# A graph-network kernel: slots of the source edges by products of one-hots in place of a scatter through DRAM

## The chip, the cores and the metric

The kernel runs on one core of a Trainium2 chip. The metric is device time in microseconds of one execution. The times before are three runs with a median of 7560.26 us (7545.61 to 7593.15). The profile comes from an execution of its own.

## What is computed

Two graph layers, each followed by a layer norm, over 6250 nodes with 256 features and 106250 directed edges (with self loops). Only the first layer touches the change. Source nodes attend over hyperedges; the "hyperedge" of an edge is its target, clipped at 1250:

```python
xh = (x @ W).reshape(num_nodes, HEADS, OUT_CH)          # 6250 x 8 x 32
eh = (hyperedge_attr @ W).reshape(num_edges, HEADS, OUT_CH)   # 1250 rows
alpha = leaky_relu(sum(concat([xh[node], eh[edge]]) * att))   # per edge and head
alpha = softmax of alpha over the edges of a node
out_e = segment_sum(Binv[edge] * alpha * xh[node], edge)
out_n = segment_sum(Dinv[node] * alpha * out_e[edge], node)
x = layernorm(x + out_n)
```

The second layer (a graph convolution and a mixture of experts) and the final norm follow and are not changed.

## The kernel before

The program is a chain of phases. Each phase has one instruction stream per engine (written out by hand, with semaphores between the engines) and ends in a barrier of all engines, so that a phase lasts as long as its slowest engine.

The edges are needed sorted by source node in buckets of 128 nodes. `phase_rank` (L126) computes for each edge a slot: the slots form a table of 128 partitions by NT = 928 tiles, and an edge lies at one place (row, tile) of it; its payload are two numbers, the node within its bucket and its hyperedge. It does this twice, j = 0 by source (for the first layer), j = 1 by target. 832 columns (ECOL) of 128 edges each hold the edges as they come.

`phase_project` (L333) is the stage of the change. GpSimd runs `EdgeScatter` (L92) there: for each of 831 columns one indirect DMA writes the payloads of 128 edges to their slots in a DRAM table, `slots_by_source` (k.SS); two semaphores limit how many are under way. Beside it, and independent of it, the 49 tiles of x and the 10 tiles of hyperedge attributes are projected: SyncE loads a tile into one of two buffers (L375, L382), TensorE turns it (two transposes, L428), ScalarE copies it out of PSUM (L403), TensorE multiplies it by W (L439, two accumulating fp32 products, four passes), ScalarE copies the result (L406), and VectorE forms the attention logits for seven tiles at a time (a multiply and a sum, L468 and L469). At the end the logits of the hyperedges are transposed (L456) and stored.

`phase_count` (L479) loads the slots back from DRAM (L516) and counts edges per node and hyperedge: VectorE makes two one-hots for each of 928 tiles (L573, 128 wide; L574, 1251 wide), TensorE multiplies them into PSUM (L593). Meanwhile GpSimd scatters the target edges, by the same class, spread over this phase and the next. `phase_softmax` follows; `phase_messages_back` (L895) loads the source slots a second time (L953).

The order on each queue is the order in the code. TensorE takes its instructions in that order; a wait holds up all that stands behind it.

Of the kernel before, what the change touches and what calls it, by code (L numbers as in the profile page):

```python
# [5 lines left out]
F32 = mybir.dt.float32  # L6
# [8 lines left out]
P = 128  # L15
# [110 lines left out]
def phase_rank(nc, k):  # L126

    with ExitStack() as ctx:
# [28 lines left out]
        fill = sb("fill", [P, NT, 2], F32)  # L157
# [8 lines left out]
        s_fillr = sem("fill_ready")  # L166
        s_fill = sem("slots_prefilled")
# [19 lines left out]
        def _(sp):  # L187
# [4 lines left out]
            sp.wait_ge(s_fillr, 1)  # L192
            sp.dma_start(k.SS.rearrange("(p t) c -> p t c", p=P), fill[:, :, :]).then_inc(s_fill, 16)
# [6 lines left out]
        def _(pool):  # L200
            o = Order(pool, s_pool)
            pool.memset(fill[:, :, :], -1.0).then_inc(s_fillr, 1)
# [23 lines left out]
            pool.wait_ge(s_fill, 16)  # L226
# [35 lines left out]
        def _(dve):  # L262
# [4 lines left out]
            for j in range(2):  # L267
# [6 lines left out]
                o(dve.tensor_copy(k.pay[:, j, :, 0], keyi[:, 0, :]))  # L274
                if j == 0:
                    o(dve.tensor_scalar(k.pay[:, 0, :, 1], key[:, 1, :], float(HYPER), None, ALU.min))
                    dve.wait_ge(s_const, 8)
                else:
                    o(dve.tensor_copy(k.pay[:, 1, :, 1], key[:, 0, :]))
# [35 lines left out]
                slot = (k.slotS, k.slotD)[j]  # L315
# [4 lines left out]
                o(dve.scalar_tensor_tensor(slot[:, :], keyi[:, 0, :], float(NT), keyi[:, 1, :], ALU.mult, ALU.add))  # L320
# [12 lines left out]
def phase_project(nc, k):  # L333

    with ExitStack() as ctx:
        sb = lambda n, s, d: ctx.enter_context(nc.sbuf_tensor(n, s, d))
        ps = lambda n, s, d: ctx.enter_context(nc.psum_tensor(n, s, d))
        sem = k.sem
        W = sb("W", [P, 2, FEAT], F32)
# [5 lines left out]
        bTs = sb("bTs", [HEADS, HCH * P], F32)  # L345
        pT = ps("pT", [P, 2, 2, P], F32)
        pX = ps("pX", [P, 2, BANK], F32)
        pC = ps("pC", [P, BANK], F32)

        s_w = sem("w_loaded")  # L350
        s_x = [sem("x_loaded0"), sem("x_loaded1")]
# [5 lines left out]
        s_cp = sem("projection_copied")  # L357
        s_b = sem("b_ready")
# [8 lines left out]
        def _(sp):  # L367
            sp.dma_start(W[:, :, :], k.W.rearrange("(c p) n -> p c n", p=P)).then_inc(s_w, 16)
            sp.dma_start(attb[:, :, :], k.att[0, :, :].partition_broadcast(P)).then_inc(s_w, 16)
            sp.wait_ge(s_xz, 1)  # L370
            with sp.Fori(0, NTILE // 2) as i:
                for u in range(2):

                    sp.wait_ge(s_xfree, i * 2 + u + 1)
                    sp.dma_start(xin[:, u, :], k.x[bass.ds((i * 2 + u) * P, P), :]).then_inc(s_x[u], 16)  # L375
            sp.wait_ge(s_xfree, NTILE)
            sp.dma_start(xin[0:LAST, 0, :], k.x[(NTILE - 1) * P:NODES, :]).then_inc(s_x[0], 16)
            for c in range(HCH):
                t = NTILE + c
                rows = min(P, HYPER - c * P)  # L380
                sp.wait_ge(s_xfree, t + 1)
                sp.dma_start(xin[0:rows, t % 2, :], k.attr[c * P:c * P + rows, :]).then_inc(s_x[t % 2], 16)  # L382
                if rows < P:

                    sp.dma_start(xin[rows:rows + 1, t % 2, :], k.attr[HYPER - 1:HYPER, :]).then_inc(s_x[t % 2], 16)
# [3 lines left out]

        @block.gpsimd  # L390
        def _(pool):
            scatter = k.sources.on(pool)
            scatter.columns(0, ECOLS)
            scatter.finish()

        @block.scalar
        def _(act):
# [11 lines left out]
            with act.Fori(0, NTILE // 2) as i:  # L409
                for u in range(2):  # L410
                    project(i * 2 + u, u, row(i * 2 + u))
            project(NTILE - 1, 0, row(NTILE - 1))
            for c in range(HCH):
                project(NTILE + c, (NTILE + c) % 2, eh[:, c, :])
# [3 lines left out]
            act.activation(bTs[:, 2 * BANK:HCH * P], pX[0:HEADS, 1, 0:2 * P], ACT.Copy, scale=-1.0).then_inc(s_bTs, 1)  # L418

        @block.tensor  # L420
        def _(pe):
            pe.wait_ge(s_w, 32)
# [19 lines left out]
            with pe.Fori(0, NTILE // 2) as i:  # L442
                for u in range(2):
                    transpose(u, i * 16 + 16)
                    project(i * 2 + u, u)
# [1834 lines left out]
```

## Time and profile before

| | |
|---|---|
| profiled execution, device time | 7562.04 us |
| its span | 7560.2 us |
| instructions | 92644 |
| TensorE matmul / weight load | 50% / 33% busy |
| VectorE | 49% |
| ScalarE | 27% |
| GpSimd | 58% |
| mean granted TensorE clock | 0.731 of 2.4 GHz |

The shares are means over phases with quite different limits. What the change is worth has to be read from the phase that it touches, between the barriers at its two ends, and from the phases next to it that read or wrote the table in DRAM. The granted clock has two levels; 1.00 is 2.4 GHz and 0.50 is 1.2 GHz, and values between are means over a stretch.

### The profile page before, as it was taken

To read this page: it belongs to the slowest core of one execution; us is meant where nothing else is said; L and a number is where in the kernel's file an instruction comes from. 1 tells how busy PE (TensorE), PEld (TensorE's weight loads), DVE (VectorE), ACT (ScalarE), POOL (GpSimd) and SP (SyncE) were. 2 spreads that over 40 slices of the span, in tenths; PEclk is the share of its full clock that TensorE was granted. 3 is DMA by queue.
4 is the path that set the end of the run, shared out by engine and by line. 5 is a ranking of instruction groups with operands and counts; after the bars stand their busy time and mean duration, and the time that the engine had idled before them with its cause. 6 is when DMAs were issued, how large, how long until landed. Compare 5 with 4: busy or idle time off the path is not lost. (4 is left out here: it accounts for less than half of the span.)

```text
span 7560.2 us, 92644 instructions
## 1 busy us (share of the span) xinstructions
PE 3810.7 (50%) x19132; PEld 2483.9 (33%) x19132; DVE 3674.5 (49%) x7173; ACT 2072.0 (27%) x3823; POOL 4409.9 (58%) x4006
## 2 busy tenths in 40 slices
PE   6211110577743333336666656555555553688862
PEld 3100000233310000014444444444344432577741
DVE  8000000688889999975555555522222227111125
ACT  0000000233369999941111111200000001222212
POOL 1677777577745555547777777277777764111134
PEclk9555555899976666667777777777777765899985
DMA  0000000233320000024455445444444562688852
GB/s 10 15 9 8 8 8 1 58 85 85 82 85 28 28 28 29 30 46 90 90 91 90 90 90 88 105 142 142 141 141 140 187 123 94 214 262 259 262 169 67
DMA packets 390251, 703.02 MB, mean 93 GB/s; under 512 B 103864, under 2 KB 248766, under 8 KB 381984
## 3 DMA queue, kind: packets, MB, share of 16 engines
q0 software_dynamic: 166464, 327.16, 20.6%
q1 hardware_dynamic: 216512, 343.08, 13.7%
q10 hardware_dynamic: 7200, 32.03, 1.1%
q14 instruction: 57, 0.47, 0.0%
q8 instruction: 18, 0.29, 0.0%
HBM read 513.06 MB, written 188.94 MB: 93 GB/s over the span
## 5 line engine op out<-in xcount | busy, mean ns | idle before, releaser
L109 POOL DMA_INDIRECT slots_by_target<-pay,target_slot x831 | 964.1, 1160 | 660.7 <-PE OE L890 427.4
L968 POOL DMA_INDIRECT rowsS<-hyperedge_rows,idxS x928 | 1049.8, 1131 | 392.3 <-issue 251.4
L1425 POOL DMA_INDIRECT rows<-h_table,idxT x928 | 968.7, 1044 | 466.6 <-issue 262.4
L109 POOL DMA_INDIRECT slots_by_source<-pay,source_slot x831 | 880.4, 1059 | 435.9 <-issue 435.9
L1447 PE MATMUL pm<-rows,ohT 128*128 128x257 f32 x1856 | 633.9, 503 | 472.8 <-issue 222.7
L890 PE MATMUL OE<-Pb,xs 128*32 128x512 f32 (+1 forms) x2352 | 410.3, 862 | 737.7 <-DVE xs L754 504.7
L593 PE MATMUL running<-onehot_edge,onehot_node 128*128 128x512 bf16 (+1 forms) x2784 | 568.6, 353 | 226.8 <-DVE onehot_edge L574 66.2
L1447 PEld LDWEIGHTS pm<-rows,ohT 128*128 128x128 f32 x1856 | 457.3, 256 | 633.8 <-issue 546.0
L1021 PE MATMUL pmS<-rowsS,ohS 128*128 128x256 f32 x1856 | 626.6, 497 | 50.1 <-DVE rowsS L1142 27.6
L1500 DVE TENSOR_TENSOR ohT<-iota,edgesT 128x512 f32<-128x512 f32 x232 | 162.3, 701 | 940.2 <-DMA xin<-_gnn_hyperedge_attr_dram 480.1
L735 DVE SCALAR_TENSOR_TENSOR Pb<-negative_b,ai,low 128x1251 f32<-128x1251 f32 x392 | 588.1, 1522 | 13.7 <-ACT low L821 13.7
L742 DVE CUSTOM_DVE_ANT_0 Pb<-Pb,log_counts_in 128x1251 f32<-128x1251 f32 x392 | 562.6, 1456 | 0.0
L1987 POOL DMA_DIRECT2D expert_outputs<-ye x161 | 87.0, 540 | 764.6 <-DVE ye L1968 747.6
L827 ACT ACTIVATE Pb<-Pb,ntop 128x1251 f32<-128x1251 f32 x392 | 523.3, 1335 | 11.3 <-DVE ntop L742 5.2
L821 ACT ACTIVATE low<-negative_b,ai 128x1251 f32<-128x1251 f32 x392 | 517.0, 1332 | 14.6 <-issue 5.2
L574 DVE TENSOR_SCALAR onehot_edge<-iota,edges 128x1251 bf16<-128x1251 f16 x928 | 518.7, 559 | 3.0 <-issue 3.0
L439 PE MATMUL pX<-W,xT 128*128 128x256 f32 x236 | 120.7, 667 | 774.8 <-issue 764.6
L1021 PEld LDWEIGHTS pmS<-rowsS,ohS 128*128 128x128 f32 x1856 | 449.6, 254 | 168.2 <-issue 89.4
L890 PEld LDWEIGHTS OE<-Pb,xs 128*32 128x32 f32 x2352 | 108.8, 161 | 1039.1 <-issue 1039.1
L593 PEld LDWEIGHTS running<-onehot_edge,onehot_node 128*128 128x128 bf16 x2784 | 263.2, 100 | 532.5 <-issue 350.7
L1968 DVE COPY ye<-pY 128x256 f32<-128x256 f32 x161 | 68.4, 425 | 690.2 <-POOLq L1990 679.7
L573 DVE TENSOR_SCALAR onehot_node<-iota,edges 128x128 bf16<-128x128 f16 x928 | 341.0, 367 | 105.7 <-PEq L597 87.7
(326 smaller groups left out, 6305.8 us busy)
## 6 DMA issues: line engine op xcount, KB each, us to landing
w<-in_L_gnn_w_dram SPq DMA_DIRECT2D x322, 512.0 KB
expert_inputs<-zeroE SPq DMA_DIRECT2D x64, 1024.0 KB
negative_log_counts<-log_counts ACTq DMA_DIRECT2D x49, 625.5 KB, 3.1
negative_log_counts<-no_edge POOLq DMA_DIRECT2D x49, 625.5 KB
log_counts_in<-negative_log_counts SPq DMA_DIRECT2D x49, 625.5 KB
xt<-expert_inputs SPq DMA_DIRECT2D x161, 128.0 KB, 2.4
expert_outputs<-ye POOLq DMA_DIRECT2D x161, 128.0 KB, 4.0
rowsS<-hyperedge_rows,idxS POOLq DMA_INDIRECT x928
```

Source lines behind the costliest of these rows:

```text
L109: self.pool.indirect_dma_start(self.table[:, :], bass.IndirectOffsetOnAxis(ap=self.slot[:, c:c + 1], axis=0), self.pay[:, c, :], None, bou ...
L574: dve.tensor_scalar(ohe[:, u, q, :], k.iota16[:, :], e[:, 1:2], None, ALU.is_equal).then_inc(s_oh, 1)
L593: last = pe.matmul(run[:, c:c + w], ohn[:, u, q, :], ohe[:, u, q, c:c + w], start=False, stop=True, skip_group_check=True)
L735: dve.scalar_tensor_tensor(Pb[:, h, :], nb[:, h, :], ai[:, u, h:h + 1], low[:, h % HALF, :], ALU.subtract, ALU.min).then_inc(s_x, 1)
L742: dve.tensor_tensor_reduce(Pb[:, h, :], Pb[:, h, :], lc[:, u, :], 1.0, CEIL, ALU.add, ALU.min, ntop[:, u, h:h + 1]).then_inc(s_m, 1)
L821: act.activation(low[:, h % HALF, :], nb[:, h, :], ACT.Identity, bias=ai[:, u, HEADS + h:HEADS + h + 1], scale=0.2).then_inc(s_low, 1)
L827: act.activation(Pb[:, h, :], Pb[:, h, :], ACT.Exp, bias=ntop[:, u, h:h + 1], scale=-1.0, accum_out=asum[:, u, h:h + 1]).then_inc(s_e, 1)
L890: last = pe.matmul(OE[CH * j:CH * j + CH, g, c:c + w], xs[:, h, :], Pb[:, h, c:c + w], start=False, stop=True, skip_group_check=True)
L968: pool.indirect_dma_start(rows[:, n % B, q, :], None, k.OEB[:, :], bass.IndirectOffsetOnAxis(ap=idx[:, n * Q + q:n * Q + q + 1], axis=0), ...
L1021: last = pe.matmul(pm[:, (u % 2) * (Q // 2) + g, 0:FEAT], oh[:, u % B, q, :], rows[:, u % B, q, 0:FEAT], start=(q % 2 == 0), stop=(q % 2 = ...
L1425: pool.indirect_dma_start(rows[:, n % B, q, 0:FEAT], None, k.H[:, :], bass.IndirectOffsetOnAxis(ap=idx[:, n * Q + q:n * Q + q + 1], axis=0 ...
L1447: last = pe.matmul(pm[:, (u % 2) * (Q // 2) + g, 0:FEAT + 1], oh[:, u, q, :], rows[:, u, q, :], start=(q % 2 == 0), stop=(q % 2 == 1))
```

## The change

The scatter of the source edges, its table in DRAM, the fill of that table and its two loads go. The slots are built in SBUF instead. For each column of 128 edges VectorE makes two one-hot matrices: one of the row of each edge's slot (128 wide, once for each of the two payload numbers and multiplied by that number plus one), and one of its tile (928 wide). TensorE multiplies them, with the edges as the contracted index, into four PSUM banks (two payload numbers by two halves of 464 tiles), all columns added up. As each slot takes one edge at most, the sum is the payload plus one, or zero where no edge lies; at the end VectorE subtracts one and writes `k.edgesS`, which stays in SBUF for counting and for the messages. A ring of 16 one-hot buffers stands between VectorE and TensorE.

The projection is woven between: TensorE places 4 columns within each of the ten hyperedge tiles, which now come first, and 16 columns with each tile of x; on VectorE the one-hots run in eight loops, 16 columns to a turn, with the logits between them. `attb` is loaded after the second tile. GpSimd has nothing to do in the stage.

```diff
 def phase_rank
-        fill = sb("fill", [P, NT, 2], F32)
-            sp.wait_ge(s_fillr, 1)
-            sp.dma_start(k.SS.rearrange("(p t) c -> p t c", p=P), fill[:, :, :]).then_inc(s_fill, 16)
-            pool.memset(fill[:, :, :], -1.0).then_inc(s_fillr, 1)
-            pool.wait_ge(s_fill, 16)
-                o(dve.tensor_copy(k.pay[:, j, :, 0], keyi[:, 0, :]))
                 if j == 0:
-                    o(dve.tensor_scalar(k.pay[:, 0, :, 1], key[:, 1, :], float(HYPER), None, ALU.min))
+                    o(dve.tensor_scalar(k.pay1[:, :, 0], keyi[:, 0, :], 1.0, None, ALU.add))
+                    o(dve.tensor_scalar(k.pay1[:, :, 1], key[:, 1, :], float(HYPER), 1.0, ALU.min, ALU.add))
...
-                o(dve.scalar_tensor_tensor(slot[:, :], keyi[:, 0, :], float(NT), keyi[:, 1, :], ALU.mult, ALU.add))
+                if j == 0:
+                    o(dve.tensor_copy(k.place[:, :, :], keyi[:, :, :]))
+                else:
+                    o(dve.scalar_tensor_tensor(k.slotD[:, :], keyi[:, 0, :], float(NT), keyi[:, 1, :], ALU.mult, ALU.add))
 def phase_project
+        RING = 16
+        ROUNDS = ECOL // RING
+        HEAD = ECOL - (NTILE // 2) * 2 * RING
+        HNT = NT // 2
+        ohp = sb("onehot_row", [P, RING, 2, P], F16)
+        oht = sb("onehot_tile", [P, RING, NT], F16)
+        pl = ps("placed_sums", [P, 4, BANK], F32)
-        @block.gpsimd
-        def _(pool):
-            scatter = k.sources.on(pool)
-            scatter.columns(0, ECOLS)
-            scatter.finish()
 tensor
+            def place(n, r):
+                pe.wait_ge(s_oh, n * 2 + 2)
+                pe.sem_inc(idle["pe"], 1)
+                for q in range(2):
+                    for g in range(2):
+                        last = pe.matmul(pl[:, 2 * q + g, 0:HNT], ohp[:, r, q, :], oht[:, r, g * HNT:(g + 1) * HNT],
+                                         start=False, stop=True, skip_group_check=True)
+                last.then_inc(s_pl, 1)
...
+            with pe.Fori(0, NTILE // 2) as i:
+                for u in range(2):
+                    transpose(u, i * 16 + 16 * (HCH // 2) + 16 + 16 * u)
+                    for r in range(RING // 2):
+                        place(i * (2 * RING) + HEAD + u * RING + r, r)
+                    project(i * 2 + u + HCH, u)
+                    for r in range(RING // 2, RING):
+                        place(i * (2 * RING) + HEAD + u * RING + r, r)
 vector
+            def onehots(first, last):
+                with dve.Fori(first, last) as i:
+                    for r in range(RING):
+                        n = i * RING + r
+                        dve.wait_ge(s_pl, n + 1)
+                        dve.sem_inc(idle["dve"], 1)
+                        at = lambda q: k.place[:, q, bass.ds(n, 1)]
+                        e = k.pay1[:, bass.ds(n, 1), :].rearrange("p a q -> p (a q)")
+                        dve.scalar_tensor_tensor(ohp[:, r, :, :], k.iota16[:, 0:P].unsqueeze(1).to_broadcast([P, 2, P]), at(0),
+                                                 e.unsqueeze(2).to_broadcast([P, 2, P]), ALU.is_equal, ALU.mult).then_inc(s_oh, 1)
+                        dve.tensor_scalar(oht[:, r, :], k.iota16[:, 0:NT], at(1), None, ALU.is_equal).then_inc(s_oh, 1)
...
+            at = 3
+            for r in range(NTILE // 7):
+                last = min(13 + 7 * r, ROUNDS)
+                onehots(at, last)
+                at = last
+                dve.wait_ge(s_cp, HCH + 7 * r + 9)
+                logits(k.a[:, 7 * r:7 * r + 7, :], k.big1[:, 7 * r:7 * r + 7, :], 7, 0)
+            dve.wait_ge(s_pl, ECOL + RING)
+            for q in range(2):
+                o(dve.tensor_scalar(k.edgesS[:, :, q].rearrange("p (g t) -> p g t", g=2), pl[:, 2 * q:2 * q + 2, 0:HNT], -1.0, None, ALU.add))
 def phase_count, def phase_messages_back
-        edges = sb("edges", [P, NT, 2], F32)
+        edges = k.edgesS
-            sp.dma_start(edges[:, :, :], k.SS.rearrange("(p t) c -> p t c", p=P)).then_inc(s_in, 16)
```

On TensorE, the head of the loop over the tiles of x in `phase_project` stands like this before; `pT` takes the transposes, `pX` the products, and the last two rows close the loop.

```order
L428 MATMUL pT<-ident,xin 128x128 [waits x_loaded0]
L428 MATMUL pT<-ident,xin 128x128
L432 ISA
L439 MATMUL pX<-W,xT 128x256 [waits xT_ready,projection_copied]
L439 MATMUL pX<-W,xT 128x256
L428 MATMUL pT<-ident,xin 128x128 [waits x_loaded1]
```

The same place of the changed kernel, from the loop's first transposes; `placed_sums` are the four banks of slots, and the three rows of a column (an address, a matmul that waits, three more) repeat eight times between the transposes and the projection.

```order
L446 MATMUL pT<-ident,xin 128x128 [waits x_loaded0]
L446 MATMUL pT<-ident,xin 128x128
L434 ISA
L438 MATMUL placed_sums<-onehot_tile,onehot_row 128x464 [waits place_onehots_ready]
L438 MATMUL placed_sums<-onehot_tile,onehot_row 128x464 x3
...
L450 ISA
L457 MATMUL pX<-W,xT 128x256 [waits xT_ready,projection_copied]
L457 MATMUL pX<-W,xT 128x256
```

The projection of a tile now stands behind 8 columns of 4 matmuls, each column behind a wait for VectorE, and 8 more follow it.

On VectorE the stage was before a memset and nine pairs of logits; its beginning:

```order
L462 MEMSET xin 128x512
L468 TENSOR_TENSOR prod<-big,attb 128x1792 [waits projection_copied,w_loaded]
L469 TENSOR_REDUCE a<-prod 128x56 [waits dve_order]
L468 TENSOR_TENSOR prod<-big,attb 128x1792 [waits projection_copied,dve_order]
L469 TENSOR_REDUCE a<-prod 128x56 [waits dve_order]
```

In the changed kernel, from the last column of the first one-hot loop over its branch to the first logits (of hyperedges) and into the second loop:

```order
L503 SCALAR_TENSOR_TENSOR onehot_row<-iota,source_place,pay_plus_one 128x256
L505 ISA
L505 TENSOR_SCALAR onehot_tile<-iota,source_place 128x928
L495 REGISTER_ALU
L495 COMPARE_AND_BRANCH
L510 TENSOR_TENSOR prod<-eh,attb 128x1280 [waits projection_copied,att_loaded]
L511 TENSOR_REDUCE bE<-prod 128x40 [waits dve_order]
...
L495 ISA
L503 ISA [waits column_placed]
L503 SCALAR_TENSOR_TENSOR onehot_row<-iota,source_place,pay_plus_one 128x256
```

The logits now wait behind the one-hots of the columns ahead of them, and the one-hots behind them wait until they are done.

## Rows read from the trace of the kernel before

**Rows 1.** Busy us (instructions) of PE, PEld, DVE, ACT, POOL by stretch; clock, DMA share, GB/s.
```profile
205.00:1349.00 1144.00, 148.39 (x364) 97.36 (x364) 34.81 (x19) 46.27 (x121) 880.44 (x831) 0.50 0.04 8
```

**Rows 2.** Timeline at the two ends of the stage: start us, us, engine, line, operation.
```profile
205.03 0.48 DVE L462 MEMSET xin<- 128x512 f32 x1 [4.17 <-PEq L128]
...
1339.58 1.09 POOL L109 DMA_INDIRECT slots_by_source<-pay,source_slot  x1 [0.30 <-issue]
...
1349.48 1.10 DVE L557 MEMSET snap<- 128x1251 f32 x1 [206.79 <-PEq L335]
```

**Rows 3.** Timeline of the projection within the stage, TensorE and ScalarE.
```profile
608.43 2.05 PE L439 MATMUL pX<-W,xT 128*128 128x256 f32 x4 [14.33 <-issue]
...
619.12 0.38 ACT L406 ACTIVATE big<-pX 128x256 f32 x1 [10.98 <-remote]
...
625.93 2.05 PE L439 MATMUL pX<-W,xT 128*128 128x256 f32 x4 [15.03 <-issue]
```

**Rows 4.** Timeline at the program's start, GpSimd.
```profile
0.91 1.64 POOL L202 MEMSET fill<- 128x1856 f32 x1 [0.29 <-POOLq L2270]
```

**Rows 5.** Timeline at the start of counting, VectorE.
```profile
1353.03 1.10 DVE L563 MEMSET onehot_edge<- 128x1251 bf16 x1 [0.21 <-issue]
1355.78 0.25 DVE L573 TENSOR_SCALAR onehot_node<-iota,edges 128x128 bf16<-128x128 f16 x1 [1.65 <-issue]
...
1366.58 0.25 DVE L573 TENSOR_SCALAR onehot_node<-iota,edges 128x128 bf16<-128x128 f16 x1 [3.25 <-issue]
```

**Rows 6.** Timeline of TensorE, 16-bit matmuls at full clock, in ranking and in counting.
```profile
155.69 0.38 PE L258 MATMUL slots_by_bucket<-off_parts,sel 113*128 113x512 f16 x1
155.91 0.30 PE L257 MATMUL slots_by_bucket<-big,upper 128*128 128x320 f16 x1
156.05 0.30 PE L258 MATMUL slots_by_bucket<-off_parts,sel 113*128 113x320 f16 x1
...
1701.60 2.31 PE L593 MATMUL running<-onehot_edge,onehot_node 128*128 128x512 bf16 x12 [0.55 <-PE running L593]
```

**Rows 7.** Timeline of TensorE in the first norm, whose tiles are turned and multiplied alike.
```profile
4794.76 0.38 PE L1270 MATMUL pT<-ident,big 128*128 128x128 f32 x2
...
4795.85 0.38 PE L1270 MATMUL pT<-ident,big 128*128 128x128 f32 x2
```

**Rows 8.** Timeline of VectorE in counting.
```profile
1698.36 0.54 DVE L574 TENSOR_SCALAR onehot_edge<-iota,edges 128x1251 bf16<-128x1251 f16 x1
1698.82 0.25 DVE L573 TENSOR_SCALAR onehot_node<-iota,edges 128x128 bf16<-128x128 f16 x1
1698.98 0.54 DVE L574 TENSOR_SCALAR onehot_edge<-iota,edges 128x1251 bf16<-128x1251 f16 x1
```

**Rows 9.** One line's instructions, the last norm: ns min/median/max, first and last start.
```profile
L2116 DVE SCALAR_TENSOR_TENSOR big<-crows,gate,big x98: 483/485/518, 7305.5 to 7443.4; 128x256 f32<-128x256 f32 x98
```

**Rows 10.** Groups by line in the stage, the logits: busy us, mean ns, idle before.
```profile
L468 DVE TENSOR_TENSOR prod<-big,attb 128x1792 f32<-128x1792 f32 x7 | 14.2, 2026 | 741.6 <-issue 741.6
L469 DVE TENSOR_REDUCE a<-prod 128x56 f32<-128x1792 f32 x7 | 14.1, 2020 | 0.2
```

**Rows 11.** One line's instructions, L573 in counting, with its idle time (us, times).
```profile
L573 DVE TENSOR_SCALAR onehot_node<-iota,edges x928: 235/254/2815, 1355.8 to 2141.4; 128x128 bf16<-128x128 f16 x186
...
  issue: 16.2, 28
```

**Rows 12.** Busy time by stretch as in the first group: counting, softmax, experts.
```profile
1600.00:1800.00 200.00, 143.82 (x713) 66.77 (x711) 174.56 (x478) 68.83 (x66) 148.01 (x120) 0.97 0.39 86
2400.00:2600.00 200.00, 70.55 (x408) 18.86 (x408) 200.00 (x244) 194.07 (x253) 107.41 (x89) 0.61 0.10 29
6800.00:7000.00 200.00, 175.61 (x1079) 149.71 (x1078) 30.54 (x79) 57.86 (x169) 21.21 (x40) 0.97 0.83 262
```

**Rows 13.** Timeline of TensorE in ranking, fp16 matmuls at half clock.
```profile
54.32 0.63 PE L257 MATMUL slots_by_bucket<-big,upper 128*128 128x512 f16 x1
54.74 0.63 PE L258 MATMUL slots_by_bucket<-off_parts,sel 113*128 113x512 f16 x1
```

## What I expect, and why

> **What bounds the kernel now.** I read the page's table of busy time first (GpSimd is the busiest engine, no engine near 100%), then busy time by stretch, because each phase ends in a barrier and so has a limit of its own. The projection stage stands out: in its 1144 us GpSimd is busy for 880, TensorE for 148 and VectorE for 35, at a granted clock of 0.50 [rows 1]. Its frame comes from the timeline: VectorE's first memset of the stage starts at 205.03, the last scatter at 1339.58, and VectorE's first memset of the next stage at 1349.48; so 1349.48 - 205.03 = **1144.5 us** from stage to stage [rows 2]. What fills it are 831 scatters of one column each, all of GpSimd's instructions there [rows 1], one after the other and about (1339.6 - 205.0)/831 = 1.37 us each, 1.06 of it busy. The projection only looks long: a tile starts every 625.93 - 608.43 = 17.5 us, while ScalarE copies its result 10.7 us after the matmul started, although the matmuls are over in 2.05 us [rows 3]. So GpSimd's issue bounds this stage, and the price of the change is the length of what takes its place.
>
> **The change part by part.**
>
> *Removed.* All 831 scatters, thus GpSimd's whole chain in the stage. Ahead of it, the 1.64 us memset at the head of GpSimd's constants, for which TensorE's first matmuls wait: 1.6 us [rows 4]. Behind it, the load of the slots from DRAM: counting's first one-hot starts at 1355.78 once that has landed; VectorE's own memsets end at 1353.03 + 1.10 = 1354.13, so 1.7 us [rows 5]. The second load of the slots, in the messages stage, lies beside a longer VectorE chain; I give it nothing (bound: 0 to 5 us). The int-to-float copies of the ranking stage replace copies of the same size: nothing, either way under 1 us.
>
> *Added on TensorE.* For each of 832 columns 4 matmuls, 128x128 one-hots by 464 columns of fp16, added into four PSUM banks. This shape is not in the trace; its neighbours are. At full clock 512 columns take 155.91 - 155.69 = 0.22 us from start to start and 320 take 156.05 - 155.91 = 0.14 [rows 6], so 0.417 ns a column and 0.14 + 144 x 0.000417 = 0.20 us for 464: 0.80 us a column of edges, 832 x 0.80 = **666 us**. Bounds: below, 464 columns at 2.4 GHz without any gap, 0.193 us, give 643; above, counting's group of 12 matmuls (4 x 1251 columns in 2.31 us, its last tail counted too) gives 0.462 ns a column, 1856 x 0.462 = 0.857 us, 713 [rows 6]. I take 666, since accumulating matmuls with weights loaded for each are what both rows show. The 59 projection tiles now stand between, on the same engine: at full clock a tile of two transposes and four matmul passes takes 4795.85 - 4794.76 = 1.09 us in the later normalisation stage, whose loop has the same form [rows 7]: 59 x 1.09 = **64 us**. TensorE in all: 730 (707 to 777).
>
> *Added on VectorE.* Two one-hots a column. Starts count here, not durations, as instructions overlap: the 128x1251 one-hot is followed after 1698.82 - 1698.36 = 0.46 us, the 128x128 one after 0.16, though they are recorded with 0.54 and 0.25 [rows 8]. So 0.267 ns an element, and 0.16 + 800 x 0.000267 = 0.374 us for 928. The row one-hot is a scalar_tensor_tensor of 256 elements; the trace has this shape in fp32 at 0.485 us [rows 9], less the 0.085 of overlap just seen, 0.40. Column: 0.774 us, 832 x 0.774 = 644. The logits, until now in idle time, are queued between them: 7 x (2.03 + 2.02) = 28, and two of five tiles at 5/7 of that, 6 [rows 10]. VectorE: **678 us**; without any overlap (0.485 + 0.46) x 832 + 34 = 820. In counting the small one-hot has a median of 0.254 and a maximum of 2.8 [rows 11]; the long ones lie beside GpSimd's elementwise work, of which this stage has none, so I use the short price.
>
> *Who waits for whom.* TensorE takes the one-hots of a column, VectorE may be 16 columns ahead (16 x 0.80 = 12.8 us). A pair of logits (4 us) is thus covered by the ring; without the ring it would cost 9 x 4. Between transposes and projection stand 8 columns, 6.4 us, which cover ScalarE's copy; x is loaded more than a tile (13.9 us) ahead. As 678 < 730, TensorE sets the end.
>
> *The clock.* The stage ran at half clock with TensorE busy 13% of the time. With 35% busy the granted clock averages 0.61, with 72% 0.97 and with 88% 0.97 [rows 12]. TensorE will be close to always busy, so I take 2.4 GHz (1.0) throughout after the first microseconds.
>
> *Sum.* Until the first column is placed 4.5 us (an estimate: three memsets, four clearing matmuls at half clock, a pair of one-hots, the hand-overs); half clock at first, 3; TensorE 730; an allowance of 12 for hand-overs that the ring doesn't hide (an estimate: 2 to 3 us at each of the few places where TensorE needs ScalarE or VectorE at once); the tail, 2.5 for the last tile and its two hand-overs, 4.05 for the last logits, 2 x 928 x 1.13 ns = 2.1 for the sums' way out of PSUM (rate of the 1792-element multiply [rows 10]) and 0.9 for the barrier: 9.5. Together 759 us in place of 1144.5: **385 less**. With 1.6 and 1.7: 389. The profiled execution took 7562.0 us (span 7560.2), the median of the runs shown is 7560.3, so both stand for the same state: 7562 - 389 = **7173 us**. Low end: 4.5 + 3 + 707 + 9.5 = 724, no stalls: 7138.
>
> **The rivals.**
>
> *VectorE bounds* (0.17): if nothing overlaps, its 820 and the ends (4.5 + 3 + 9.5 = 17) give 837, 307 less, and with the 3.3 outside the stage **7252**. For it: the two-input form is known only in fp32 and here has two broadcast inputs and three addresses from registers for each column. Against: the counting loop also computes an address for each instruction and keeps 0.62 us for a pair [rows 8].
>
> *Loops pay for each turn* (0.05): VectorE's work is cut into eight loops of 16-column turns, TensorE has one of 32. In counting's first turn VectorE paused 3.25 us on issue [rows 5]; if each of its 52 turns did so, 678 + 169 + 17 = 864, 280 less, and **7278**. Against: over all of counting, "issue" held the small one-hot up 28 times for 16.2 us in all [rows 11]. The Trainium skill (Runtime: NRT & Kernel Launch, section Instruction fetch mechanics) says that a taken branch whose target is no longer in the instruction memory waits for a fetch. By that rule and the 3.25 us row the time would be this rival's; the small total of [rows 11] shows no such wait for a loop of like length.
>
> *Late hand-overs stay* (0.06): if ScalarE goes on getting TensorE's results 8 us late, tiles come every 17.5 us [rows 3], 59 x 17.5 + 17 = 1050, 95 less, **7464**. Against: the same tile loop runs at 1.09 us in a stage without scatters [rows 7], and the scatters are what this stage loses.
>
> *TensorE stays at 1.2 GHz* (0.04), the case that ends slower: 512 columns then take 54.74 - 54.32 = 0.42 us [rows 13], 464 take 0.381, a column 1.52, 832 of them 1267, tiles 128: 1395 + 17 = 1412, 268 more, **7826**. Against: only stretches with much idle time had this clock [rows 12]. It decides when 730 + 665 f exceeds 1144 - 17, so if more than f = 0.60 of the work is done at low clock. A share from 0.47 to 0.70 would leave the time within 1% (0.03).
>
> **How the numbers follow.** The forecast has 0.65, the rivals 0.17, 0.05, 0.06, 0.04 and 0.03. The range goes from 7135 (the low end) to 7285, which takes in the first two rivals and leaves out 0.13 and a little of the forecast's own edges. Within 1% (about what a measurement of this kernel can tell from no change) means 7485 to 7636: faster 0.93, same 0.03, slower 0.04.
>
> **What would show it.** No GpSimd in the stage; a granted clock near 1.0 and TensorE over 90% busy there; placing matmuls 0.20 us apart; a VectorE pair every 0.77 us where it isn't held, and VectorE waiting for TensorE, not the reverse; tiles every 13.9 us. If TensorE waits for the one-hots, VectorE's price was wrong; if both wait, the loops or hand-overs; if matmuls stand 0.38 apart, the clock.

## The result, and the profile after

| | before | after |
|---|---|---|
| median of the timed runs (us) | 7559.8 (7538.5 to 7609.6, 10 runs) | 7127.7 (7073.3 to 7160.9, 10 runs) |
| profiled execution (us) | 7562.0 | 7131.3 |
| ratio | | 0.9418, 95% interval 0.9389 to 0.9447 |

The changed kernel is 432 us faster; 389 were forecast, and 7127.7 lies 7 us under the low end of the range (7135). The direction and the mechanism hold, and the gain was sized too small. The table gives the length of each stage, from its first VectorE memset (or first VectorE instruction) to that of the next, in the two profiles and in one more of each kernel (e5 and e1, below).

| stage (us) | before | before, e5 | after | after, e1 |
|---|---|---|---|---|
| ranking | 205.0 | 205.2 | 203.4 | 203.7 |
| **projection and placing** | **1144.5** | **1144.7** | **731.2** | **731.2** |
| counting | 802.1 | 802.2 | 792.0 | 789.2 |
| softmax | 1157.6 | 1157.9 | 1160.5 | 1159.2 |
| messages | 1454.3 | 1472.8 | 1455.9 | 1473.3 |
| first norm, gather, routing | 1689.3 | 1706.2 | 1694.0 | 1707.2 |
| experts and last norm | 1107.4 | 1124.0 | 1092.6 | 1061.8 |

The stage of the change repeats to 0.3 us and counting, in these four, to 3. The messages stage, the stages behind it and the experts differ by 13 to 31 us between executions of one and the same kernel: what is below that there says nothing on the change. So the gain is 413.3 us in the stage, 1.6 ahead of it and 10 to 13 in counting. In the profiled pair the kernel gained 430.7 us, 41.9 more than the 388.8 of the forecast's sum: 27.8 of them in the stage (413.3 for 385.5), 8.4 in counting (10.1 for 1.7), and 5.6 in the later stages, where such a difference means nothing.

Busy time by stretch of the changed kernel (columns as in [rows 1]): its first microseconds, 200 us of its middle, its end.

```profile
203.43:210.00 6.57, 4.83 (x13) 1.74 (x14) 4.45 (x12) 0.38 (x1) 0.00 (x0) 0.50 0.41 120
...
500.00:700.00 200.00, 200.00 (x1031) 106.86 (x1029) 192.34 (x477) 11.14 (x29) 0.00 (x0) 1.00 0.03 10
...
920.00:934.60 14.60, 6.13 (x31) 3.15 (x29) 6.29 (x5) 0.77 (x2) 0.00 (x0) 0.77 0.00 0
```

Where GpSimd was the busy engine and the clock 0.50 [rows 1], GpSimd has nothing, TensorE is busy for 200 of 200 us at a granted clock of 1.00, and VectorE for 192. Timeline of the two ends of the stage, and of one tile in between:

```profile
203.43 0.48 DVE L490 MEMSET xin<- 128x512 f32 x1 [3.79 <-PEq L128]
...
207.55 0.93 PE L438 MATMUL placed_sums<-onehot_tile,onehot_row 128*128 128x464 f16 x2 [0.33 <-DVE onehot_tile L505]
...
500.26 0.47 DVE L503 SCALAR_TENSOR_TENSOR onehot_row<-iota,source_place,pay_plus_one 128x256 f16<-128x256 f16 x1
500.65 0.45 DVE L505 TENSOR_SCALAR onehot_tile<-iota,source_place 128x928 f16<-128x928 f16 x1
501.02 0.47 DVE L503 SCALAR_TENSOR_TENSOR onehot_row<-iota,source_place,pay_plus_one 128x256 f16<-128x256 f16 x1
...
502.58 0.38 PE L446 MATMUL pT<-ident,xin 128*128 128x128 f32 x2
502.80 6.43 PE L438 MATMUL placed_sums<-onehot_tile,onehot_row 128*128 128x464 f16 x32
...
509.06 1.03 PE L457 MATMUL pX<-W,xT 128*128 128x256 f32 x4
...
509.93 6.43 PE L438 MATMUL placed_sums<-onehot_tile,onehot_row 128*128 128x464 f16 x32
...
510.30 0.38 ACT L408 ACTIVATE big<-pX 128x256 f32 x1 [6.92 <-PE pX L457]
...
516.19 0.38 PE L446 MATMUL pT<-ident,xin 128*128 128x128 f32 x2
...
924.64 0.38 PE L446 MATMUL pT<-ident,xin 128*128 128x128 f32 x2
...
931.50 2.28 DVE L527 TENSOR_SCALAR edgesS<-placed_sums 128x928 f32<-128x928 f32 x2
...
934.60 1.10 DVE L607 MEMSET snap<- 128x1251 f32 x1 [0.82 <-PEq L332]
```

How to read it: 32 placing matmuls take 509.06 - 502.80 = 6.26 us, so one follows the other after 0.1956; projection adds 0.22 (transposes) and 0.87, 1.09 us a tile; a tile takes 516.19 - 502.58 = 13.61 us. ScalarE copies the result 0.2 us after the matmuls end, where it was 8.6 us late before [rows 3]. The stage is 4.1 us to the first placing, 717.1 of TensorE without a gap (207.55 to 924.64), and 10.0 for the last tile, its logits, the sums' way out and the barrier: 731.2. What TensorE waited for ahead of its placing matmuls, and who waited for them (us in all, times):

```profile
L438 PE MATMUL placed_sums<-onehot_tile,onehot_row x3328: 359/359/591, 207.6 to 924.4; 128*128 128x464 f16 x196
its engine sat idle before it (us, times) until:
  issue: 2.9, 10
  DVE onehot_tile L505: 0.3, 1
who waited for it (us, times):
  DVE onehot_row L503: 17.5, 24
```

In the whole stage TensorE waits 0.3 us for one-hots, ahead of the first column; VectorE waits 17.5 us for TensorE.

### The profile page after: what moved, and what is told of

The parts are those of the page before. It is cut to its first block and busy times, and to the rows that moved or that the text cites. A ratio compares the mean times of both kernels' runs of the same rounds, so it can differ in the third digit from the quotient of the medians.

```text
span 7129.6 us, 105198 instructions
## 1 busy us (share of the span) xinstructions
PE 4410.4 (62%) x22464; PEld 2790.4 (39%) x22464; DVE 4324.7 (61%) x8841; ACT 2071.9 (29%) x3823; POOL 3533.0 (50%) x3174
## 5 line engine op out<-in xcount | busy, mean ns | idle before, releaser
L438 PE MATMUL placed_sums<-onehot_tile,onehot_row 128*128 128x464 f16 x3328 | 671.1, 360 | 0.3 <-DVE onehot_tile L505 0.3
L595 POOL TENSOR_TENSOR log_counts<-snap 128x1251 f32<-128x1251 f32 x49 | 130.1, 2656 | 972.5 <-ACT snap L663 970.5
L624 DVE TENSOR_SCALAR onehot_edge<-iota,edgesS 128x1251 bf16<-128x1251 f16 x928 | 512.1, 552 | 0.0
L438 PEld LDWEIGHTS placed_sums<-onehot_tile,onehot_row 128*128 128x128 f16 x3328 | 326.0, 98 | 314.7 <-issue 2.9
```

What stands on the lines that cost most here:

```text
L438: last = pe.matmul(pl[:, 2 * q + g, 0:HNT], ohp[:, r, q, :], oht[:, r, g * HNT:(g + 1) * HNT], start=False, stop=True, skip_group_check=True)
```

## The experiments

**e1, the changed kernel again.** No edit.

> The changed kernel once more, unaltered, as the base for the runs beside it, and to see how far single stages differ from one execution to the next. In the two profiles so far the stage of the change takes 413 us less, the counting stage 10 less (802.1 against 792.0 from first memset to first memset of the next stage), the stages from softmax to routing together 9 more, and the experts with the last normalisation 14.8 less (1107.4 against 1092.6). If the 10 of counting belong to the change, counting takes 792 +- 2 again; if it is scatter, it may be 800. I expect the 14.8 at the end, where the experts' weights are loaded, to be scatter: another value between 1085 and 1115. Median 7128 +- 20.

Ratio to before 0.9441 (0.9401 to 0.9482). Placing stage 731.20 (731.17 before it), counting 789.2, experts and last norm 1061.8. e1's median is 7157.4 us, within the forecast's range, but beside a kernel before of 7606.1: the gain is above the forecast here too. The median of one and the same kernel can thus shift by 30 us, more than the 7 by which the range was missed. Counting's gain lies at its start. Its first snapshot (ScalarE copies the running counts out of PSUM after each of the 49 buckets) comes 21.8 us after the stage's start in both profiles of the changed kernel, against 33.3 and 33.2 in those of the kernel before. What follows it scatters: with the same counting code the whole stage took 785.3 (e9) to 798.4 us (e12), always less than the 802 before. The 14.8 us gained at the end in the first pair are scatter: e1 has another 30.8 less with the same code.

**e2, the load of the slots put back.**

```
+            sp.dma_start(again[:, :, :], <950 KB of x>).then_inc(s_in, 16)      # counting
+            sp.dma_start(again[:, :, :], <950 KB of x>).then_inc(s_in, 16)      # messages
```

> Puts one part of the change back by itself: SP again loads 950 KB (here the first rows of x into a buffer nobody reads, as many bytes in rows of the same length per partition) at the head of the counting stage and at the head of the messages stage, and the same engines wait for it as before. Theory: the price of that load at the start of counting is not the 1.7 us that I read on VectorE, but what TensorE waits for, since SP gives TensorE its leave only once the load has landed, and the following 950 KB prefill is late with it: counting 800 to 803 us instead of 792, its first snapshot about 33 us after the stage's start instead of 22, median of the kernel 8 to 11 more. Rival 1 (the forecast's 1.7 is right and the 10 us come from TensorE's clock, which was at half speed in the stage ahead): counting 793 to 795. Rival 2 (nothing): 792. In the messages stage both say 0, at most 5.

Ratio 0.9422 (0.9382 to 0.9462), not to be told from e1's. Line of the snapshots in counting; the times behind the durations are the starts of the first and the last:

```profile
L665 ACT ACTIVATE snap<-running x49: 1212/1213/1214, 957.2 to 1705.4; 128x1251 f32<-128x1251 f32 x49
```

957.2 - 935.5 (the stage's first memset) = 21.7 us, the same as without the load. My theory fell: the load does not delay the start of counting. Counting as a whole took 806.5, in one profile; the 17 us beyond e1 arose after the start, in ups and downs over the buckets, and their cause stays open. Messages: 1474.7 against 1473.3, so the second load shows no cost, as forecast.

**e5, the kernel before again.** No edit.

> The kernel before once more, unaltered, for a second profile of it: is the slow start of its counting stage its own? There its first snapshot stood 33.3 us after the stage's first memset, against 21.7 to 22.7 in all five profiles with the new projection stage, with and without the load of the slots put back; in between lie pauses of TensorE (7.05 and 4.79 us) and of VectorE (3.25 us) that end with no landing of a load. If it belongs to that program: 33 again, counting 800 to 804, projection stage 1144 +- 2. If it was one execution's: 22 to 23 and counting 789 to 795.

One run, 7614.7 us. Projection stage 1144.7, counting 802.2, first snapshot 1383.1 - 1349.9 = 33.2 us after its start. TensorE at the start of counting:

```profile
1355.00 0.82 PE L580 MATMUL running<-onehot_edge,onehot_node 128*128 128x512 bf16 x2 [204.67 <-issue]
1362.88 2.25 PE L593 MATMUL running<-onehot_edge,onehot_node 128*128 128x512 bf16 x6 [7.05 <-remote]
1369.91 2.25 PE L593 MATMUL running<-onehot_edge,onehot_node 128*128 128x512 bf16 x6 [4.79 <-SPq L526]
```

The pauses of 7.05 and 4.79 us stand in both profiles of this kernel to the last digit. In the changed kernel the same place reads:

```profile
939.31 1.23 PE L630 MATMUL running<-onehot_edge,onehot_node 128*128 128x512 bf16 x3 [12.46 <-DVE onehot_edge L613]
941.85 3.82 PE L643 MATMUL running<-onehot_edge,onehot_node 128*128 128x512 bf16 x12 [1.32 <-DVE onehot_node L623]
946.18 2.31 PE L643 MATMUL running<-onehot_edge,onehot_node 128*128 128x512 bf16 x12 [0.50 <-SPq L576]
```

**e6, the kernel before with its slots kept in SBUF.**

```
+            sp.wait_ge(s_sorted, 1)                                             # projection, at the end
+            sp.dma_start(k.edgesS[:, :, :], k.SS...).then_inc(s_out, 16)
-            sp.dma_start(edges[:, :, :], k.SS...).then_inc(s_in, 16)            # counting, messages
```

> The kernel before, with one part of the change alone: the slots are still scattered to DRAM, but loaded once, at the end of the projection stage, into a tile that stays, and neither counting nor messages load them. If the load at the head of counting were what held its start, the first snapshot would come 22 us after the stage's start instead of 33; as putting the load back did nothing to it in the changed kernel (21.7 us), I expect 32 to 34 if the pauses belong to the code of that stage's first turn. The projection stage ends with the load in it, some 4 us later: 1148. Messages: the same within its scatter (1454 to 1475).

Ratio 1.0003 (0.9975 to 1.0031). First snapshot after 1382.5 - 1351.4 = 31.1 us: without the load 2.1 us are gained, about the 1.7 of the forecast, and 9 us of pauses remain (3.58 and 5.48 before TensorE's first groups). I had expected 32 to 34. The rest of what counting's start gained is not the load's.

**e3, one payload only.**

```
-                for q in range(2):
+                for q in range(1):
```

> TensorE places only the first of the two numbers of an edge: 2 of the 4 matmuls of each column are left out, everything on VectorE stays (the hyperedge numbers then stay -1, so the later stages count nothing and only the stage of the change is to be read). Theory (TensorE ends the stage, VectorE is the next bound close below it): TensorE's work falls to 326 + 64 = 390 us, VectorE's 832 x 0.765 + 34 = 671 remain, with some 10 at the ends: stage 680 to 690 us instead of 731, VectorE never waiting for TensorE in the middle. If VectorE's real pace without TensorE's waits were slower than 0.765, up to 731; if the pair were faster unhindered, below 670. On the clock: TensorE would be 57% busy at 2.4 GHz; a fall to 1.2 GHz would show as matmuls 0.38 apart in part of the stage and need not lengthen it.

Here TensorE leaves out half of its placing, so that only this stage can be read. It took 685.5 us. Busy time in its middle, and the starts of two columns' first one-hots:

```profile
500.00:600.00 100.00, 76.83 (x297) 23.97 (x295) 99.51 (x253) 6.15 (x16) 0.00 (x0) 0.97 0.04 11
...
599.91 0.49 DVE L503 SCALAR_TENSOR_TENSOR onehot_row<-iota,source_place,pay_plus_one 128x256 f16<-128x256 f16 x1
...
600.68 0.49 DVE L503 SCALAR_TENSOR_TENSOR onehot_row<-iota,source_place,pay_plus_one 128x256 f16<-128x256 f16 x1
```

Halving TensorE's placing brings 46 us and no more: VectorE, now busy 99.5%, is the next bound, with 0.77 us a pair (0.774 forecast). So TensorE did set the end of the stage. Its clock stayed at 0.97 although it was busy for only 77% of this stretch, with gaps of about 0.2 us.

**e4 and e7, the projection not woven in.** e4 has all tiles ahead of the placing, e7 behind it.

```
+            for c in range(HCH): transpose(...); project(c, c % 2)
+            with pe.Fori(0, NTILE // 2) as i: ... transpose(...); project(...)
+            with pe.Fori(0, ROUNDS) as i: ... place(i * RING + r, r)            # e7: this loop first
```

> The projection is not woven in: TensorE first does all 59 projection tiles one after the other as in the kernel before, VectorE the logits beside them, and only then the 832 columns are placed. Theory (weaving hides the hand-overs to ScalarE and the logits): a tile alone takes 3.25 us at half clock in the kernel before while nothing was late; at full clock the matmuls halve, 0.3 + 1.0 + hand-overs 0.7 = 2.1 us: 59 x 2.1 = 124 and some 10 for the small products, then 651 for the placing: stage 795 us, 64 more than 731. Rival 1 (the clock stays at half while only tiles run): 59 x 3.25 = 192, stage 865. Rival 2 (weaving is worth nothing, a tile costs 1.09 us either way): 735.

> The projection not woven in, in the other order: all 832 columns are placed first, then the 59 tiles run alone, with the logits beside them. With the tiles first the stage took 865 us, at half clock (0.50) and 3.2 us a tile, although TensorE was busy 71 to 77% there; counting keeps 0.97 at 72%. Theory A (what decides is the gaps of 0.7 us in each tile, the clock falls back soon after the placing ends): 651 for the placing, 59 x 3.2 = 190 and the ends, stage 860 to 870. Theory B (the clock stays where it was when the tiles begin): a tile 2.1 us at full clock, stage 790 to 800.

Ratios to before 0.9621 (0.9568 to 0.9674) and 0.9615 (0.9546 to 0.9684); stages 865.3 and 858.5 us, so the weaving is worth 134 and 127 us. A stretch of e4's tiles, then e7's tiles right behind the placing:

```profile
300.00:360.00 60.00, 46.12 (x112) 30.78 (x113) 8.09 (x4) 12.34 (x36) 0.00 (x0) 0.50 0.14 41
```

```profile
862.46 1.10 PE L457 MATMUL pX<-W,xT 128*128 128x256 f32 x4 [0.86 <-ACT xT L405]
...
864.64 1.10 PE L457 MATMUL pX<-W,xT 128*128 128x256 f32 x4 [0.86 <-ACT xT L405]
...
874.35 2.04 PE L457 MATMUL pX<-W,xT 128*128 128x256 f32 x4 [0.72 <-ACT xT L405]
...
877.53 2.04 PE L457 MATMUL pX<-W,xT 128*128 128x256 f32 x4 [0.72 <-ACT xT L405]
```

Tiles alone start 2.18 us apart at full clock, and 3.18 once the clock has come down to 0.50, where it stays although TensorE is busy 77% (e4). In e4 I had expected full clock, and the rival (865) came; in e7 the clock came down from 1.00 within the tile loop itself, which has a gap of 0.7 to 0.9 us in each tile. The busy share does not tell the two cases apart: e3 had 77% too, at 0.97. What in the tile loop brings the clock down stays open. Of the 127 us some 59 x (2.18 - 1.09) = 64 are hand-overs that the weaving hides; 59 x (3.18 - 2.18) = 59 go with the clock (an estimate from these four rows).

**e9 and e10, fewer one-hot buffers.** The loops stay at 16 columns a turn.

```
-        ohp = sb("onehot_row", [P, RING, 2, P], F16)
+        ohp = sb("onehot_row", [P, BUFS, 2, P], F16)      # e9: BUFS = 4, e10: 2; oht alike, r % BUFS
```

> The changed kernel with 4 pairs of one-hot buffers in place of 16; the loops stay as they are. With 16 TensorE never waited, and the 12 us that I had allowed for hand-overs were not spent. Theory (the ring is what covers the logits): after a pair of logits VectorE is back with a pair of one-hots 4.05 + 0.77 + 0.1 us later, 4 columns cover 3.1, or 4.2 where a tile's projection falls between: TensorE waits 0.7 to 1.8 us at each of 7 pairs, stage 736 to 746 us instead of 731.2. Rival (a ring of 4 is enough, the tiles' projection on TensorE gives the slack): 731 to 733.

> The same with 2 pairs of buffers. Theory (now the hand-overs between VectorE and TensorE lie on the path at each column): the gap between a column's end and the start of the column that reuses its buffer is 0.25 + 0.87 + 0.2 us, a buffer's turn 2.1 us with the placing, 1.05 us a column in place of 0.86: stage 880 to 930 us. If hand-overs are half as long, 0.95 a column: 800 to 830. If hand-overs are hidden even so: below 760.

One run each, 7133.0 and 7411.5 us; stages 768.8 and 994.2. Both cost more than I had worked out (10 and about 170): 37.6 and 263. Waits of the placing matmuls in e9, and one of them:

```profile
  issue: 46.0, 89
  DVE onehot_tile L506: 25.3, 8
```

```profile
605.56 6.64 PE L439 MATMUL placed_sums<-onehot_tile,onehot_row 128*128 128x464 f16 x19 [3.22 <-DVE onehot_tile L506]
```

A logits pair ends at 604.1, the next one-hots come from 604.56, and TensorE had run dry 3.22 us before 605.56. The working had 0.7 to 1.8 us for such a place. The rest is small gaps (the 46.0 count those of the weight loads too). The allowance of 12 us that I added for hand-overs was not needed because the ring is 16 deep, not because hand-overs are free.

**e8 and e11, scatters of target edges beside the new stage.**

```
+            scatter.columns(0, EARLY)                          # e8: 476 columns in one go
+            for t in range(NTILE - 1):                         # e11: 7 columns a tile, then 7 more, 343 in all
+                pool.wait_ge(s_cp, HCH + t + 2)
+                scatter.columns(t * PER, t * PER + PER)
```

> Adds to the changed kernel what it took away beside the projection: GpSimd, idle there now, scatters 476 of the 831 columns of target edges in the projection stage (the prefill of their slots moves there too), none in counting, the other 355 in the softmax stage as before. Theory A (GpSimd's scatters are what makes ScalarE's results late; the kernel before had TensorE's results copied 8 us late beside them): TensorE then waits in each tile for what 8 columns, 6.3 us, do not cover, 2 to 4 us, for the 48 tiles: projection stage 830 to 920 instead of 731. Theory B (the lateness belonged to the old loop, not to scatters): 731 to 740. On counting: GpSimd is busy 542 of its 790 us, but TensorE's 569 us of matmuls and the 49 stops for a snapshot fill the stage, so without the scatters 775 to 790; if GpSimd held it after all, 650 to 700.

> Scatters of target edges beside the projection again, but paced: 7 columns (9.6 us of scattering) after each projected tile of 13.6 us, as counting has 7 in its 15 us, 343 in all, and none in counting. With 476 in one go TensorE came down to one instruction (matmul or weight load) in 1.39 us, 432 of them in 600 us, and the stage took 1330. Theory A (a backlog that builds up only while scatters follow each other without pause and drains in pauses): TensorE nearly undisturbed, stage 731 to 760, slots of counting and softmax as before. Theory B (each scatter holds TensorE up while it lasts): 70% of the time at a tenth of the pace; the paced scatters then wait for the tiles, so 343 x 1.37 = 470 us of slow time on top: stage 1100 to 1250.

e8 is slower than the kernel before: ratio 1.0165 (1.0115 to 1.0216), stage 1330.3 us, far above either theory's figure. e11: one run, 7278.8 us, stage 912.8, between its theories. Counting, freed of its scatters in both, gained nothing beyond its scatter (787.1 and 791.6). Two stretches of e8 (with scatters, and after them), then one of the kernel before:

```profile
303.00:503.00 200.00, 39.04 (x72) 8.36 (x72) 14.62 (x34) 0.77 (x2) 152.50 (x157) 0.50 0.02 2
...
1103.00:1303.00 200.00, 200.00 (x1030) 106.79 (x1029) 192.35 (x477) 11.11 (x29) 0.00 (x0) 1.00 0.03 10
```

```profile
303.00:503.00 200.00, 29.67 (x72) 19.61 (x72) 5.75 (x3) 9.19 (x24) 153.03 (x155) 0.50 0.05 9
```

Beside the scatters TensorE completes 72 matmuls and 72 weight loads in 200 us, one instruction in 1.39 us on average, in two programs whose TensorE has different work there; without them 1030 and 1029. The kernel before had 12 such instructions in a tile, 12 x 1.39 = 16.7 us: that is its tile, 16.1 to 17.5 us and mostly 16.8 [rows 3]. The late hand-overs came back too, and longer: e8's projection matmuls end at 370.6, and ScalarE copies their result at 458.36.

```profile
369.98 0.58 PE L471 MATMUL pX<-W,xT 128*128 128x256 f32 x1 [2.22 <-issue]
...
458.36 0.38 ACT L422 ACTIVATE big<-pX 128x256 f32 x1 [99.88 <-remote]
```

How e8 comes out of it (last scatter at 885.10):

```profile
906.26 0.55 PE L452 MATMUL placed_sums<-onehot_tile,onehot_row 128*128 128x464 f16 x1 [2.26 <-issue]
911.16 0.54 PE L452 MATMUL placed_sums<-onehot_tile,onehot_row 128*128 128x464 f16 x1 [4.36 <-issue]
911.86 5.49 PE L452 MATMUL placed_sums<-onehot_tile,onehot_row 128*128 128x464 f16 x13 [0.16 <-issue]
```

The slow pace outlives the last scatter by 26 us. In the kernel before the last scatter starts at 1339.58 [rows 2], and the pauses of counting end by 1370, 30 us later: counting began inside that after-effect, which fits the 9 us that e6 left unexplained; no run shows it by itself. e11, whose last 20 scatters ended 5 us before counting, had its first snapshot after 20.4 us: not every run of scatters leaves such a tail.

In e11 the pacing did not come about. Single scatters stood for up to 69 us on GpSimd, and then up to 48 followed each other without a pause. Two stretches, the first within one scatter of 64.90 us (from 435.56), the second within a run of scatters from 500.76 on:

```profile
440.00:500.00 60.00, 60.00 (x309) 32.20 (x308) 60.00 (x158) 3.45 (x9) 60.00 (x1) 1.00 0.04 11
525.00:560.00 35.00, 13.82 (x26) 3.30 (x27) 9.52 (x16) 0.38 (x1) 27.08 (x27) 0.52 0.04 5
```

TensorE kept its full pace until about 523, 22 us into that run, and then fell to the slow one. So the slow pace begins late and ends late, which speaks for theory A's backlog; what builds up is not shown.

**e12, GpSimd busy without DMA.**

```
+            for i in range(200):
+                o(pool.tensor_tensor(spare[:, 0:HC], spare[:, 0:HC], spare[:, 0:HC], ALU.add))
```

> The changed kernel with GpSimd busy beside the projection without any DMA: 200 additions of 128x1251 fp32 into a tile that nobody reads, 2.65 us each by counting's row, 530 us in all. Theory A (it is GpSimd's DMA descriptors that slow TensorE): TensorE's instructions keep their pace; only VectorE may lose time where it meets GpSimd on the way to SBUF: in counting the small one-hot reaches 2.8 us beside such work and has a median of 0.25, so at most one long one for each addition, 200 x 2.4 less the 60 us that VectorE has to spare: stage 731 to 1150, TensorE waiting for one-hots. Theory B (any busy GpSimd slows TensorE's instructions): matmuls 1.4 us apart as beside the scatters, without VectorE being late, stage above 1150.

One run, 7525.8 us; stage 1120.0, near the upper end of theory A. Of the window from 300 to 600 us, the one-hots:

```profile
L512 DVE SCALAR_TENSOR_TENSOR onehot_row<-iota,source_place,pay_plus_one x62: 485/2487/2490, 299.6 to 599.3; 128x256 f16<-128x256 f16 x62
...
L514 DVE TENSOR_SCALAR onehot_tile<-iota,source_place x61: 2462/2464/2471, 302.0 to 596.9; 128x928 f16<-128x928 f16 x61
```

Here a column's four matmuls still take only 1.71 us in all (0.39 apart; the granted clock of the window is 0.52), and TensorE waits for VectorE, whose one-hots take 2.49 and 2.46 us in place of 0.48 and 0.46, about one GpSimd addition (2.33) more or less. In e8 they kept 0.485 and 0.46. So the scatters slow TensorE's instructions and the additions VectorE's: two mechanisms. The Trainium skill (SBUF — State Buffer, section Who interferes with whom) says that VectorE in a 2-port mode contends with GpSimd, and that whichever issues first has the shared pair of ports for the whole instruction, while the other is fully blocked. The 2.46 us agree with such a wait; in which mode the one-hots run, no row shows.

No version beat the changed kernel. e9's one run is as short (7133.0) only because its later stages happened to be short; its own stage is 37.6 us longer.

## Why the prediction was right, and where it was wrong

The mechanism held (GpSimd's chain goes, TensorE sets the new length), and three terms of the sum were mis-sized, each so that the forecast gain came out too small: the placing (666 us, measured 651), the allowance for hand-overs (12 us, measured nothing between the first column and the last) and the start of counting (1.7 us, measured 11.5).

**The bound before** was named rightly (GpSimd's 831 scatters), but the late hand-overs were left without a cause. They go with the scatters: gone in e4, where the same tile loop runs alone (a result is copied 0.2 us after its matmuls), back in e8. The rival "late hand-overs stay" was argued against rightly.

**The placing term missed by 15 us.** "464 columns 0.20 us", so 666; it is 0.1956, so 3328 x 0.1956 = 651. I had taken the pitch from two rows rounded to 0.01 us [rows 6]; 0.0044 us too much, 3328 times. The Trainium skill (TensorE: Matmul & The Clock Gate, section "Wait — 56ns, not 53.3ns?") gives columns at 2.4 GHz and 2.5 ns for each matmul, 0.1958 here by an estimate; the trace agrees.

**The allowance of 12 us for hand-overs missed by all of it**: TensorE's waits come to 0.3 us for one-hots. The working said itself that the ring covers the logits and that 8 columns cover ScalarE; the allowance then priced the same hand-overs again. e9 and e10 show what it would have cost with less cover.

**The other terms of the stage hold**: head 4.1 for 4.5, half clock at first 1.8 for 3 (what 651 and 59 x 1.09 leave of the 717.1), projection 1.09 us a tile, tail 10.0 for 9.5. Thus 759 - 731.2 = 27.8 us, 15 + 12 and 0.8 of the rest.

**"Count start 1.7" was the wrong reason for part of the gain.** At counting's start the load is worth 2.1 us in the kernel before (e6) and nothing in the changed one (e2). The start gained 33.3 - 21.8 = 11.5 us, as the pauses of TensorE and VectorE in it are gone. That these were an after-effect of the scatters fits e8; no run shows it by itself. I had read the pause of 3.25 us in [rows 5] and put it to the loop's first turn.

**The low end** (7135) stood on the fastest matmuls and no stalls. In the stage it held (724 against 731.2); outside it I had allowed 3.3 us of gain where 11.7 came in the profiled pair, and nothing for the 30 us by which a later stage differs between executions of one kernel.

**VectorE** was priced rightly (0.774 for 0.77), and its rival (7252) fell with it. **Loops paying for each turn** fell: the one-hots of the changed kernel show no pause on issue. The Trainium skill (Runtime: NRT & Kernel Launch, section Instruction fetch mechanics) says that a taken branch whose target is no longer in the instruction memory waits for a fetch; no such wait shows in these loops.

**The clock** came out as forecast (1.00), but the argument from the busy share [rows 12] was too weak to carry it: at 77% busy e4 holds 0.50 and e3 0.97. In the weave TensorE is busy without a gap, at 1.00; which trait of the weave keeps the clock up, no run separates. Of the other signs that were named, GpSimd is absent, tiles come every 13.6 us (13.9 forecast), and VectorE waits for TensorE, not the reverse.

## What to carry to other kernels

Price an instruction that runs thousands of times by the pitch over a long row of them, and do not add an allowance for waits whose cover the same working has just counted. Weave short dependent matmul groups into a dense stream: alone, 59 tiles cost 190 us, woven in 64. And a stage that no longer uses GpSimd is not free room for it: scatters there cost TensorE 182 to 599 us of stage and gained nothing where they were taken away, and elementwise work of 466 us cost VectorE 389.

## What the runs showed of the hardware that I had not expected

- Beside unbroken indirect scatters of 128 short rows TensorE completes one instruction in 1.39 us on average (144 in 200 us, in two different programs), though it neither shares data with them nor waits for them; the pace returns 26 us after the last scatter. In e11 it set in 22 us after a run of scatters began. Which resource they share is open, and no run here tells whether the recording of the profile has a part in it.
- The granted clock stayed at 0.50 with TensorE 77% busy in a loop of f32 tiles with a gap of 0.7 us each, and fell from 1.00 to 0.50 in that loop; with the same busy share and gaps of 0.2 us it stayed at 0.97.
- VectorE's one-hots took 2.46 us in place of 0.46 beside GpSimd additions, for the two-input form and the one-input form alike.
